# Value products of an attention chain in two groups of eight heads instead of four groups of four

## The edit

The value products stand in slots 10 (heads 0 to 7) and 18, which is slot 2 of the next step (heads 8 to 15), two quads back to back; they stood in slots 6, 10, 14 and 18. ScalarE's copy of ps_pv moves from slot 3 to 4. On VectorE the first layernorm's statistics move from slot 6 to 2, their aggregate from 7 to 10, and the reciprocals from 12 to 11.

```diff
-ACT_AT = {"x1T": 1, "xnT": 2, "o_sb": 3, "mrow": 5, "xn_0": 12, "xn_1": 13, "v": 14}
-DVE_AT = {"st2_0": 2, "aggr2": 3, "st1_0": 6, "st1_1": 6, "aggr1": 7, "x2_0": 10, "x2_1": 10,
-          "recip": 12, "x1": 14}
+ACT_AT = {"x1T": 1, "xnT": 2, "o_sb": 4, "mrow": 5, "xn_0": 12, "xn_1": 13, "v": 14}
+DVE_AT = {"st2_0": 2, "aggr2": 3, "st1_0": 2, "st1_1": 2, "aggr1": 10, "x2_0": 10, "x2_1": 10,
+          "recip": 11, "x1": 14}
...
-QUADS_AT = {0: 6, 1: 10, 2: 14, 3: 18}
+QUADS_AT = {0: 10, 1: 10, 2: 18, 3: 18}
```

## The program it belongs to

```
x = x + attn_a(layernorm(x))      # 16 heads of 8 channels, rotary positions on q and k
x = x + ffn(layernorm(x))         # ffn: W + up_aux @ (lora_up @ (lora_down @ down_aux))
x = x + attn_b(layernorm(x))      # 16 heads of 8 channels, scaled ternary weights
x = x + ffn(layernorm(x))

# in both attentions, for each head
scores = q @ k.T / sqrt(8)
out    = softmax(scores) @ v
```

## Baseline

| | before |
|---|---|
| median of 3 runs | 1005.26 us (1002.96 to 1007.76) |
| profiled execution, its own time | 1010.54 us |
| its span | 1008.8 us |
| mean granted TensorE clock | 0.985 of full speed |
| maxima, VectorE, L693 | 1024 of 683 ns |
| exponentials, ScalarE, L565 | 1024 of 596 ns |

### Its profile

One profiled execution on the slowest core, in us unless ns is written; L12 is line 12 of the kernel. 1 busy time (PEld: TensorE's weight loads), 2 busy tenths in 40 slices (PEclk: granted clock), 3 DMA queues, 4 the chain that ended last, 5 costly groups with the idle time before them and its releaser, 6 DMA issues.

```text
span 1008.8 us, 31066 instructions
## 1 busy us (share of the span) xinstructions
PE 968.4 (96%) x9716; PEld 648.4 (64%) x9716; DVE 825.3 (82%) x1841; ACT 847.7 (84%) x1859; POOL 711.0 (70%) x979
## 2 busy tenths in 40 slices
PE   5889999999999999999999999999999999999896
PEld 4656666666666666666666666666666666666554
DVE  6867888888888888878888888887888888888765
ACT  5479999999999999888888888888888888888673
POOL 3967999999999999987556556655655665565243
PEclk7989999999999999999999999999999999999998
DMA  5754555655565555565565565555455655655411
GB/s 157 194 149 125 155 156 150 168 158 139 151 172 148 149 161 152 128 177 147 147 169 148 147 158 163 156 151 159 141 153 166 162 157 143 165 163 142 118 48 42
DMA packets 144854, 149.74 MB, mean 148 GB/s; under 512 B 26346, under 2 KB 126954, under 8 KB 135578
## 3 DMA queue, kind: packets, MB, share of 16 engines
q1 hardware_dynamic: 144770, 148.68, 54.0%
HBM read 112.00 MB, written 34.60 MB: 145 GB/s over the span
## 4 chain that ended last, share of the span: by engine, by line
PE 56%; DMA 18%; SPq 16%; issue 3%; DVE 2%; POOL 2%; ACT 2%; POOLq 0%; DVEq 0%; ACTq 0%
PE ps_st L816 16%; PE ps_pv L846 16%; PE ps_mx L833 13%; DMA rs<-o_sb 9%; SPq L368 5%; DMA scale_dram<-rinv 5%; SPq L387 3%; SPq L400 3%; PE ps_small L917 2%; DMA qs<-mrow 2%; PE ps_small L883 2%; SPq L382 2%; PE ps_small L886 2%; PE ps_small L903 2%; PE ps_small L909 2%
## 5 line engine op out<-in xcount | busy, mean ns | idle before, releaser
L693 DVE TENSOR_REDUCE mx<-ps_mx 128x2 f32<-128x512 f32 x1024 | 667.3, 683 | 127.5 <-PE ps_mx L833 120.7
L565 ACT ACTIVATE pt<-ps_st 128x512 f32<-128x512 f32 x1024 | 582.9, 596 | 120.9 <-PE ps_st L816 115.2
L816 PE MATMUL ps_st<-qs,ks 102*128 102x256 bf16 x2048 | 394.2, 275 | 13.2 <-DMA qs<-mrow 10.5
L833 PE MATMUL ps_mx<-ks,qs 100*128 100x256 bf16 x2048 | 395.1, 274 | 8.1 <-DVE mx L693 4.1
L846 PE MATMUL ps_pv<-pt,vpad 128*32 128x256 f32 x4096 | 274.4, 385 | 0.5 <-ACT pt L565 0.5
L816 PEld LDWEIGHTS ps_st<-qs,ks 102*128 102x128 bf16 x2048 | 172.3, 97 | 156.3 <-issue 92.6
L833 PEld LDWEIGHTS ps_mx<-ks,qs 100*128 100x128 bf16 x2048 | 188.5, 98 | 57.4 <-DVE mx L693 21.2
L490 POOL TENSOR_TENSOR x1b<-x,pack_rows 128x256 f32<-128x256 f32 x64 | 46.6, 729 | 182.3 <-DVE x L728 149.7
L846 PEld LDWEIGHTS ps_pv<-pt,vpad 128*32 128x32 f32 x4096 | 106.9, 109 | 99.0 <-issue 38.1
L464 POOL TENSOR_TENSOR ctxw<-o_sb,rb 128x512 f32<-128x512 f32 x62 | 79.0, 1274 | 11.5 <-DMA rb<-scale_dram 11.4
L440 POOL TENSOR_TENSOR part<-rest,part 128x512 bf16<-128x512 f32 x62 | 71.8, 1158 | 4.9
(11 more groups left out here) (98 smaller groups left out, 1062.1 us busy)
## 6 DMA issues: line engine op xcount, KB each, us to landing
qs<-q_dram SPq DMA_DIRECT2D x63, 576.0 KB
ks<-k_dram SPq DMA_DIRECT2D x189, 192.0 KB
rb<-scale_dram SPq DMA_DIRECT2D x124, 128.0 KB
q_dram<-part SPq DMA_DIRECT2D x64, 192.0 KB
k_dram<-part SPq DMA_DIRECT2D x192, 64.0 KB
xa<-in_x SPq DMA_DIRECT2D x16, 256.0 KB, 3.0
xr<-in_x SPq DMA_DIRECT2D x16, 256.0 KB, 3.8
mid<-x SPq DMA_DIRECT2D x16, 256.0 KB, 5.4
```

What stands on the lines that cost most here:

```text
L565: nc.scalar.activation(pt[:, u, h % 4], ps_st[:, ST_BANK[h]], ACT.Exp, scale=float(D) ** -0.5).then_inc(exp_ok, 1)
L693: nc.vector.tensor_reduce(mx[:, n.ring(2, 2), :, h], ps_mx[:, h % 2], AX, ALU.max, negate=True).then_inc(mx_ok, 1)
L816: last = mm(ps_st[:, ST_BANK[h], s], ks[0:KALL, r, h, s * 128:s * 128 + 128], qs[0:KALL, r, h, :], start=True, stop=True)
L833: last = mm(ps_mx[:, h % 2, i], qs[0:KMAX, r, h, i * 128:i * 128 + 128], ks[0:KMAX, r, h, :], start=True, stop=True)
```

## Timing with the edit

The kernel now needs 5.1% more time.

| | before | after |
|---|---|---|
| median | 1004.11 us (4 runs) | 1056.73 us (4 runs) |
| ratio | | 1.0509, 95% interval 1.0477 to 1.0542 |
| span of the profiled execution | 1008.8 us | 1053.9 us |
| mean granted TensorE clock | 0.985 | 0.988 |

A forecast was written before the change was run, and what follows sets the result against it. The prediction took TensorE, busy for 96% of the span, to bound the kernel. Saving 0.37 us twice a turn over 64 turns gives 47 us; half was counted, 1005 - 23 = 982 us, range 958 to 1010.

The forecast's parts named there:

- TensorE bounds the kernel: Whole span: TensorE is the limit, busy for 96% against VectorE's 82% and ScalarE's 84%.
- A second quad (16 matmuls, four heads) behind the first costs 0.73 us, so 47 us are saved: Joined groups on TensorE: 0.73 us instead of 1.10, so 0.37 us saved twice a turn, 64 turns, 47 us.
- half of the saving arrives: Whole kernel: of the 47 us saved on TensorE, half was counted, 1005 - 23 = 982 us.
- VectorE's idle time is filled by the statistics and results: On VectorE, idle 120.7 us for scores: statistics and results now fill what it idles during a long group.
- The wait for the sums' DMA doubles: VectorE's wait for the DMA fed by a later copy, 27.9 us before, doubles and partly reaches TensorE through two maxima buffers.
- The prediction's way to a slower kernel: VectorE waits some 1.2 us a turn for the sums' DMA, stopping TensorE: about 1020 us; slower by over 0.5%, chance 0.17.
- GpSimd limits the first half: GpSimd is 90% busy or more in nearly the whole first half, so a turn there can shorten little.

## Afterwards

### Why the prediction was wrong

The main cause: joining the value products makes TensorE withhold scores for 1.97 us at a time instead of 1.10 us, and the engines that live on its scores, ScalarE and VectorE, stand idle for longer behind each group. With both pairs of groups joined and nothing else changed but ScalarE's copy (slot 3 to 4) the kernel took 1044.5 us against 1001.6 us, ratio 1.0428; with one pair joined, 1.0206 (the later, heads 8 to 15) and 1.0251 (the earlier, heads 0 to 7).

The second cause is VectorE's aggregate in slot 10 instead of 7. It is smaller only in company: put back in the changed kernel it brings the ratio from 1.0509 to 1.0368, about 1.4%, but moved alone, with the short groups, it cost 6.7% (1068.9 us against 1001.6). Each of the two is enough to make the kernel slower, and the costs don't add.

Point by point:

- **TensorE bounds the kernel, with 96% against 82% and 84%, so what it saves shows in the time, and a longer group holds up nobody but through the sums' DMA.** This is the step that failed: what the long group does to ScalarE was put at nothing. The average hides that in the first half of the kernel before (100 to 450 us) ScalarE was busy for 319.9 of 350 us, 91%, 13.6 us of a turn of 14.9 us. With only the later pair joined it idled 1.54 us in a turn behind that group (in slot 18, which is slot 2 of the next step), where short groups had left it idle 0.67 us; it worked for the rest of the turn, and the turn became 15.25 us. In the second half ScalarE had more room (260.6 of 300 us, 87%), and the turn still went from 14.75 to 15.01 us; which engine carries that loss wasn't separated.
- **A second quad (16 matmuls, four heads) behind the first costs 0.73 us, so 47 us are saved.** Mis-sized: it costs 0.87 us (1.97 less 1.10), so 0.23 us is saved at a joint and at most 29 us in all. The span of 1.93 us for 32 matmuls gives starts 50 ns apart and not 46, 0.80 us for 16; another 0.07 us isn't explained. That half of the saving arrives was a guess without terms of its own.
- **VectorE's idle time is filled by the statistics and results.** The aggregate, the rstd and the results that need it are a round trip: VectorE, GpSimd (0.20 and 1.02 us), VectorE. With three slots between the aggregate and the results the wait for rstd was 5.7 us in all. In one slot it is 81.8 us. The prediction looked at where VectorE idles and not at what its next instruction needs.
- **The wait for the sums' DMA doubles.** It went the other way, 27.9 to 2.9 us. Turns that are 0.4 to 1.3 us longer leave the transfer more time to land, which fits but wasn't tested by itself. The prediction's way to a slower kernel, about 1020 us, was built on this wait; it had the sign right by luck, as its mechanism did not happen. Its sum doesn't come out either: 64 x 0.5 us on 1005 are 1037 us, and a few us of saving don't bring that to 1020.
- **GpSimd limits the first half.** It was busy 92% there before (323.5 of 350 us) and 84% after. As no turn became shorter, no run shows whether it would have been a limit.

The Trainium skill, on the page "Perfetto Trace Analysis", section "Optimization Strategy", says that the same gap repeating on an engine that should be saturated can mean too few buffers for the next tile. By that rule the 1.54 us in each turn point at ScalarE's three score tiles. The trace agrees in part: the gap repeats each turn, and TensorE's weight loads, with the later pair alone, waited 46.1 us for ScalarE to free a score tile (34.5 us before), so TensorE could have run further ahead. A kernel with more score tiles wasn't tried.

The Trainium skill, on the page "Perfetto Trace Analysis", section "Matmul Optimizations", says that it's important that matmuls execute back-to-back in batches. Here larger batches of the value products, joined alone, left the granted clock where it was (0.985 before, 0.986 with them) and made the kernel 4.3% slower.

What stays open: whether the statistics in slot 2 and the reciprocals in slot 11 bring anything. With them the joined groups took 1039.2 us, without them 1044.5 us, and the intervals of the two ratios (1.0329 to 1.0406, and 1.0395 to 1.0461) overlap.

Nor was the wait for q priced by itself. With no value products in slot 6, the linear layer's product in slot 9 comes to its bank while ScalarE still copies q out of it, and its weight loads waited 28.7 us with both pairs joined. Moving that product to slot 11, and VectorE's results that read it to slot 12, removed the wait and gave one of 47.8 us to the next product in the same bank, and the kernel took 1087.7 us against 1008.0. It isn't the main cause, as the later pair alone has hardly any of this wait (7.5 us, 6.8 before) and still costs 2.1%.

Last, joining also spaces the groups unevenly. Two short groups one slot apart, with scores between them, weren't tried, so the length of a group isn't told apart from its nearness to the next.

### What to carry to other kernels

When an engine feeds others through few buffers, the longest stretch in which it feeds nobody matters as much as its total work: before joining groups to save switches, set the length of the joined group against what each consumer has in its buffers, and against that consumer's idle time in a turn of the densest stage rather than over the whole run. Keep slots between a producer, another engine's short operation on it, and the instruction that needs the answer: VectorE's idle time was of no use here while the next instruction in its stream waited for GpSimd. And price two parts of a change both alone and together, as the smaller one in company (1.4%) was the dearer one alone (6.7%).

### What the runs showed of the hardware

- A switch between groups of f32 value products and bf16 scores was worth 0.23 us: 1.10 us for 16 matmuls, 1.97 us for 32. In the kernel before and in the changed one the weight loads behind such a group show the same 0.41 us of "issue" idle, whatever the group's length.
- In the first half, behind the long group in slot 2 ScalarE idled 1.54 us and behind the one in slot 10 only 0.58 us (both pairs joined alone): the same stretch without scores left one consumer idle for very different times. That the work it has at each place decides this is likely and wasn't tested.
- Two losses on the same engines don't add: the joined groups alone cost 4.3%, the late aggregate alone 6.7%, both together with the statistics and reciprocals moved as well 5.1%.
